# Attention and channel mix on one core: v in products of 512 columns, and a reordered start

## The chip, the cores and the metric

The kernel runs on one core of a Trainium2 chip. The time is the device time of one execution in microseconds (us), and lower is better. Engines are called TensorE (PE in the profile, PEld its weight loads), VectorE (DVE), ScalarE (ACT), GpSimd (POOL) and SyncE (SP, which here only starts DMAs).

## What is computed

For 16 batches of 256 tokens with 128 channels, all in float32, x is normalised by token and goes through causal attention with 16 heads of 64 and through a channel mix with a one-token shift; both are added to x.

```
xn = layernorm(x)
q, k, v = split(einsum('bse,ehd->bshd', xn, qkv_w) + qkv_b)
probs = softmax(where(tril, q @ k.T / sqrt(64), -0.7*max))
attn = einsum('bqhd,hde->bqe', probs @ v, out_w) + out_b
xp = xn shifted by one token
r = sigmoid((mu_r*xn + (1-mu_r)*xp) @ W_r.T)
kk = square(relu((mu_k*xn + (1-mu_k)*xp) @ W_k.T))
y = x + attn + r * (kk @ W_v.T)
```

## The kernel before

**Steps.** Each engine has its own program, and semaphores tie them together. A batch is four steps (t = 0 to 3), each for a group of four heads (two pairs). The attention of a group goes through a pipeline over steps: in step s TensorE makes its scores (`score_pair`, L413) into the banks ps_head0 to 3, DVE adds the mask and takes the row maxima (`top_head`, L658), ACT takes exp (`exp_head`, L577), DVE or POOL divides by the sum; in step s+1 TensorE transposes the probabilities (`turn_head`, L427) into the same banks and ACT (head 1) or DVE copies them out (`copy_head`, L587, L684); at the end of step s+2 TensorE multiplies by v (`pv_work`, L457) into ps_attn; in step s+3 it makes the output product (`out_work`, L357 into ps_out). The program starts at step -4, for preparation, and batch 0 begins with step 0; the middle batches are a loop, the last steps are written out in `drain`.

**Side jobs.** The projections of the running and the next batch are jobs in a table, JOBS, up to four for each step: `("qk", p)` makes q and k of pair p, `("v", n)` a quarter of the values, mix_rk and mix_v the channel mix, xT the transposes of the next batch's xn. Job i goes into the bank ps_side0 or ps_side1 in turn, and TensorE waits until the job before in that bank was copied out. The order within a step on TensorE is: scores, jobs 0 and 1, out_work, job 2, the transposes, job 3, pv_work. ACT copies the jobs out, between its exps (L552 for q and k with their bias, L557 for v).

**Precision.** Projections and output product are made as three products of rounded parts (`split_product`, L357): high by high, high by low and low by high, in float32r, which goes through in one record. Products in plain float32 (scores, probabilities by v, mix) show two records each. So a qk job is six products of 256 columns, and a v job six too: the 128 tokens of a block by 256 columns of four heads, for two blocks. The high parts are rounded copies (`upper_weights`, L541 on ACT and L642 on DVE; `split_weights`, L305 on POOL), the low parts the differences (`lower_weights`, L648 on DVE; L308 on POOL). qkv_w comes in four chunks of four heads: ACT and DVE split chunk 0, DVE chunk 1, POOL chunks 2 and 3.

**The start.** TensorE multiplies 12 times a tile of zeros (L351), then transposes xn of batch 0 (L372). ACT copies the result to xnT (L564) and then, rounded, to xnT_hi (L565); DVE makes xnT_lo = xnT - xnT_hi (L724), on which every projection waits. POOL makes x_step from xnT (L335). The bias of v enters through the output: v's bias times out_w is eight products of one column (L487) at the end of step 1, which DVE adds to out_b (L776).

**Memory.** The side banks, like every PSUM bank used here, hold 512 float32 columns. v is [128 tokens of a block, 2 blocks, 16 heads x 64] in SBUF, and only one copy of it and of qk exists, so ACT writes new values when the pv_work that read the old ones is through.

Of the kernel before, what the change touches and what calls it, by code (L numbers as in the profile page):

```python
# [5 lines left out]
ALU = mybir.AluOpType  # L6
# [19 lines left out]
GROUP_COLS = GROUP * D  # L26
# [23 lines left out]
CHUNKS = (slice(0, 4), slice(4, 8), slice(8, 12), slice(12, 16))  # L50

# [5 lines left out]
class Step:  # L57
# [14 lines left out]

    def count(self, per_batch, so_far):
        return self.turn * per_batch + (self.c // STEPS) * per_batch + so_far
# [4 lines left out]
    def groups(self):  # L79
        return self.count(STEPS, self.t + 1)  # L80

# [26 lines left out]
def build(nc, x, xT, qkv_w, qkv_b, out_w, out_b, w_r, w_k, w_v, mu_r, mu_k, outT):  # L108
    with ExitStack() as ctx:
# [67 lines left out]
        weights_in = sem("weights_in")  # L177
# [50 lines left out]
        WEIGHT_LOADS, CONSTS = 4, 5  # L228
# [30 lines left out]
        def _(sync):  # L259
            def load_weights():  # L260
                for n, heads in enumerate(CHUNKS):
                    sync.dma_start(wqkv[:, heads, :], qkv_w[:, heads, :]).then_inc(qkv_w_in[n], 16)
                sync.dma_start(wr_sb[:], w_r).then_inc(weights_in, 16)
                sync.dma_start(wk_sb[:], w_k).then_inc(weights_in, 16)
                sync.dma_start(wv_sb[:], w_v).then_inc(weights_in, 16)
                sync.dma_start(wo[:], out_w.rearrange("(c p) e -> p c e", p=P)).then_inc(weights_in, 16)
# [18 lines left out]
        def _(pool):  # L285
# [35 lines left out]
            def step_work(s):  # L321
# [18 lines left out]
                if s.number() == 2:  # L340
                    pool.wait_ge(wo_hi_done, 1)
                    pool.tensor_tensor(wo_parts[1][:], wo[:], wo_parts[0][:].bitcast(F32),
                                       ALU.subtract).then_inc(wo_split, 1)
# [4 lines left out]
        def _(pe):  # L348
            pe.wait_ge(y_free, 16)
            for _ in range(WARM_UP):  # L350
                pe.matmul(ps_attn[:, 0:P], y[:, 0:P], y[:, P:TOKENS], start=True, stop=True)  # L351
# [9 lines left out]
            def side_work(s, i):  # L361
# [5 lines left out]
                if last.has_job(n):  # L367
                    wait(pe, side_free[JOBS[last.t][n][0]], last.job(n))
                if kind == "xT":
# [11 lines left out]
                elif kind == "v":  # L381
                    group = what[0]
                    if s.number() is not None and s.number() < STEPS:
                        pe.wait_ge(weights_split[chunk_of((group + 1) * GROUP - 1)], 3)
# [444 lines left out]
```

## Time and profile before

| | us |
|---|---|
| median of 3 runs | 511.88 (511.8 to 512.62) |
| the profiled execution, its own time | 512.31 |
| its span in the profile | 510.5 |
| TensorE busy | 503.2 (99%) |
| ACT busy | 435.8 (85%) |
| DVE busy | 428.2 (84%) |
| POOL busy | 169.1 (33%) |
| moved by DMA | 8.78 MB, 17 GB/s in the mean |

The span is cut by the profiler to the first and the last instruction; times in the rows below are in microseconds from its start. A matmul that is busy may stand behind another in the pipeline, so the distance from one start to the next tells more of TensorE than the busy time of a record does. Four steps of a middle batch take about 31 us.

### The profile page before, as it was taken

What the parts mean: (1) busy time and instruction counts of PE and PEld (TensorE: products, weight loads), DVE (VectorE), ACT (ScalarE), POOL (GpSimd) and SP (SyncE); (2) the same over time, 40 slices, a digit from 0 to 9 for tenths busy, and PEclk for the clock granted to TensorE, in tenths of its full rate; (3) what the DMA queues carried; (4) which work ended last, traced back from release to release, by engine and by line L of the source; (5) the groups of instructions that cost most, each with busy time, mean ns of one, the idle gap of its engine ahead of it and who ended that gap; (6) DMA issues with size and microseconds to landing.
All of it is one profiled execution on the core that took longest, in us unless ns stands there. A gap on an engine that the chain in (4) does not pass through costs nothing.

```text
span 510.5 us, 16592 instructions
## 1 busy us (share of the span) xinstructions
PE 503.2 (99%) x4520; PEld 441.9 (87%) x4520; DVE 428.2 (84%) x2266; ACT 435.8 (85%) x1543; POOL 169.1 (33%) x346
## 2 busy tenths in 40 slices
PE   7999999999999999999999999999999999999997
PEld 7888898898898888888898888988988888988986
DVE  5798898898888988887988988988888888888876
ACT  3988988988988988988988888988889889889884
POOL 5552323323233332323323332332423323233221
PEclk9999999999999999999999999999999999999999
DMA  7000010101001010010100001010010100100000
GB/s 212 13 1 3 3 32 0 31 0 30 1 0 31 0 31 0 0 31 0 31 0 12 19 0 31 0 31 0 0 31 0 31 0 0 31 0 21 3 22 11
DMA packets 11599, 8.78 MB, mean 17 GB/s; under 512 B 1472, under 2 KB 11072, under 8 KB 11584
## 3 DMA queue, kind: packets, MB, share of 16 engines
q1 hardware_dynamic: 11008, 8.59, 5.6%
q8 instruction: 7, 0.11, 0.1%
q10 hardware_dynamic: 576, 0.01, 0.1%
q14 instruction: 8, 0.07, 0.0%
HBM read 6.50 MB, written 2.10 MB: 17 GB/s over the span
## 4 chain that ended last, share of the span: by engine, by line
PE 95%; ACT 2%; DVE 2%; issue 1%; POOL 0%; DVEq 0%; POOLq 0%
PE ps_side L357 28%; PE ps_head L413 18%; PE ps_attn L457 17%; PE ps_head L427 16%; PE ps_out L357 9%; PE ps_side L396 1%; PE ps_side L397 1%; ACT probs L577 1%; PE ps_side L400 1%; PE ps_attn L351 1%; PE ps_side L372 1%; ACT qk L552 1%; DVE scores L658 0%; PE ps_out L487 0%; ACT v L557 0%
## 5 line engine op out<-in xcount | busy, mean ns | idle before, releaser
L577 ACT ACTIVATE probs<-scores,neg_top 128x128 f32<-128x128 f32 (+1 forms) x512 | 229.4, 454 | 58.8 <-DVE neg_top L658 58.8
L317 POOL TENSOR_TENSOR probs<-probs,inv_total 128x128 f32<-128x128 f32 (+1 forms) x256 | 124.9, 509 | 297.5 <-DVE inv_total L668 297.5
L658 DVE CUSTOM_DVE_ANT_0 scores<-ps_head,mask 128x128 f32<-128x128 f32 (+1 forms) x512 | 156.9, 353 | 38.9 <-issue 38.8
L552 ACT ACTIVATE qk<-ps_side,bias 128x256 f32<-128x256 f32 x256 | 105.0, 462 | 1.9 <-PE ps_side L357 1.9
L684 DVE COPY probsT<-ps_head 128x384 f32<-128x384 f32 x191 | 97.4, 550 | 7.7 <-PE ps_head L427 4.4
L413 PE MATMUL ps_head<-qk 64*128 64x256 f32 (+1 forms) x1024 | 101.1, 337 | 0.3 <-ACT qk L552 0.3
L577 ACT ACTIVATION_READ_ACCUMULATOR probs<-scores,neg_top 128x1 f32 x512 | 100.4, 196 | 0.0
L413 PEld LDWEIGHTS ps_head<-qk 64*128 64x128 f32 x1024 | 83.2, 187 | 16.8 <-issue 10.4
L457 PE MATMUL ps_attn<-probsT,v 128*64 128x256 f32 x992 | 94.3, 332 | 0.1
L427 PE MATMUL ps_head<-ident,probs 128*128 128x128 f32 x768 | 94.3, 272 | 0.0
L457 PEld LDWEIGHTS ps_attn<-probsT,v 128*64 128x64 f32 x992 | 61.4, 136 | 30.4 <-issue 9.8
L427 PEld LDWEIGHTS ps_head<-ident,probs 128*128 128x128 f32 x768 | 86.0, 141 | 1.8 <-issue 0.2
L675 DVE TENSOR_SCALAR probs<-probs,inv_total 128x128 f32<-128x128 f32 (+1 forms) x256 | 71.7, 322 | 2.9
L357 PE MATMUL ps_side<-xnT_hi,wq_hi 128*128 128x256 f32 x128 | 42.5, 332 | 1.5 <-DVE xnT_lo L724 1.5
L658 DVE DVE_READ_ACCUMULATOR2_ANT neg_top<- 128x1 f32 x512 | 42.6, 83 | 0.0
L687 DVE TENSOR_TENSOR attnT_lo<-ps_attn,attnT_hi 128x512 fp32r<-128x512 f32 x62 | 42.5, 686 | 0.0
L668 DVE RECIPROCAL inv_total<-total 128x2 f32<-128x2 f32 x256 | 39.9, 156 | 1.3 <-ACT probs L577 1.3
L593 ACT CAST attnT_hi<-ps_attn 128x512 fp32r<-128x512 f32 x62 | 36.8, 594 | 3.3 <-PE ps_attn L457 1.3
L357 PE MATMUL ps_side<-wv_hi,xnT_hi 128*128 128x256 f32 x128 | 37.4, 292 | 1.4 <-ACT qk L552 1.4
L357 PE MATMUL ps_out<-attnT_hi,wo_hi 128*128 128x256 f32 x128 | 37.8, 296 | 0.1
L557 ACT COPY v<-ps_side 128x512 f32<-128x512 f32 x64 | 37.1, 579 | 0.0
L357 PE MATMUL ps_side<-xnT_lo,wk_hi 128*128 128x256 f32 x128 | 36.1, 282 | 0.0
(92 smaller groups left out, 844.2 us busy)
## 6 DMA issues: line engine op xcount, KB each, us to landing
x_in<-x SPq DMA_DIRECT2D x16, 128.0 KB, 2.2
x_res<-xT SPq DMA_DIRECT2D x16, 128.0 KB, 2.3
outT<-y SPq DMA_DIRECT2D x16, 128.0 KB, 1.8
wqkv<-qkv_w SPq DMA_DIRECT2D x4, 384.0 KB, 5.8
wo<-out_w SPq DMA_DIRECT2D x1, 512.0 KB, 6.7
mix_wr<-w_r SPq DMA_DIRECT2D x1, 64.0 KB, 6.2
mix_wk<-w_k SPq DMA_DIRECT2D x1, 64.0 KB, 5.8
mix_wv<-w_v SPq DMA_DIRECT2D x1, 64.0 KB, 5.6
```

The costliest lines, as they stand in the source:

```text
L317: last = pool.tensor_tensor(block_probs, block_probs, inv_total[:, k, b:b + 1].to_broadcast([P, width]), ALU.mult)
L357: mm = pe.matmul(out, weights[a], acts[b], start=first and n == 0, stop=last and n == len(parts) - 1)
L413: mm = pe.matmul(ps_head[2 * j + n][:, cols], qk[at, pair, b * P:(b + 1) * P], qk[at, pair, TOKENS:TOKENS + (b + 1) * P], start=True, stop ...
L427: mm = pe.transpose(ps_head[k][:, cols], probs[:, u.t % 2, k, cols], ident[:])
L457: mm = pe.matmul(out[at, queries], v[:, b, h * D:(h + 1) * D], probsT[:, u.t % 2, 2 * j + n, cols], start=(b == 0), stop=(b == QB - 1))
L552: last = act.activation(qk[:, p, cols], out[:, cols], ACT.Identity, bias=bias[:, n, p:p + 1])
L577: last = act.activation(probs[:, s.t % 2, k, cols], scores[:, k, cols], ACT.Exp, bias=neg_top[:, k, b:b + 1], scale=-1.0, accum_out=total[ ...
L658: last = dve.tensor_tensor_reduce(scores[:, k, cols], ps_head[k][:, cols], mask[:, cols], -D ** -0.5, HIGHEST, ALU.add, ALU.min, neg_top[: ...
L668: dve.reciprocal(inv_total[:, k, :], total[:, k, :]).then_inc(inv_done, 1)
L675: last = dve.tensor_scalar(block_probs, block_probs, inv_total[:, k, b:b + 1], None, ALU.mult)
L684: dve.tensor_copy(probsT[:, u.t % 2, k, :], ps_head[k][:, 0:CAUSAL]).then_inc(probsT_dve, 1)
L687: dve.tensor_tensor(attnT_lo[:, u.t % 2, cols], out, attnT_hi[:, u.t % 2, cols].bitcast(F32), ALU.subtract).then_inc(attnT_split, 1)
```

## The change

- A v job is now one block of 128 tokens by eight heads, 512 columns in each product, so three products where there were six. `("v", n)` is half n // 2, block n % 2. The v jobs of the second half both come in step 2, and qk 6 moves from step 2 to step 1.
- For the first input alone ACT leaves out the copy to xnT; DVE makes xnT_lo from the bank in PSUM and then copies xnT out itself; TensorE waits for that copy ahead of the next job in the bank.
- Chunk 1's high parts are made by ACT, behind xnT_hi, and no longer by DVE.
- The eight products of v's bias stand at four places in steps 0 and 1: two, three, two and one of them.
- The zeros are 10 ahead of the transposes of xn and 4 behind them.
- The load of wo goes ahead of the last chunk of qkv_w, with a semaphore of its own (wo_in).
- POOL makes wo's low part in four pieces. At the end out_work of the last group waits for attnT_lo piece by piece, and DVE's `split_attn(s2)` stands ahead of `late_work(s)` and `mix_work(s1)`.

```diff
-WARM_UP = 12
+WARM_UP = (10, 4)
+V_BIAS_PAIRS = {(0, 0): (0, 1), (0, 1): (2, 3, 4), (1, 0): (5, 6), (1, 1): (7,)}
+V_HEADS = HEADS // 2
+V_COLS = V_HEADS * D
 JOBS = ((("qk", 2), ("qk", 3), ("v", 0), ("v", 1)),
-        (("qk", 4), ("qk", 5), ("v", 2), ("mix_rk",)),
-        (("qk", 6), ("qk", 7), ("v", 3), ("xT",)),
+        (("qk", 4), ("qk", 5), ("qk", 6), ("mix_rk",)),
+        (("qk", 7), ("v", 2), ("v", 3), ("xT",)),
         (("qk", 0), ("qk", 1), ("mix_v",)))
+WO_PIECES = tuple(slice(2 * n, 2 * n + 2) for n in range(PAIRS // 2))
...
+    def first_input(self):
+        return isinstance(self.turn, int) and self.number() < 0
+    def values(self):
+        return self.count(STEPS, 2 * (self.t // 2 + 1))
...
                 for n, heads in enumerate(CHUNKS):
+                    if n == len(CHUNKS) - 1:
+                        sync.dma_start(wo[:], out_w.rearrange("(c p) e -> p c e", p=P)).then_inc(wo_in, 16)
                     sync.dma_start(wqkv[:, heads, :], qkv_w[:, heads, :]).then_inc(qkv_w_in[n], 16)
...
+            def products_of_zeros(n):
+                for _ in range(n):
+                    pe.matmul(ps_attn[:, 0:P], y[:, 0:P], y[:, P:TOKENS], start=True, stop=True)
             pe.wait_ge(y_free, 16)
-            for _ in range(WARM_UP):
-                pe.matmul(ps_attn[:, 0:P], y[:, 0:P], y[:, P:TOKENS], start=True, stop=True)
+            products_of_zeros(WARM_UP[0])
...
+                    if s.number() == -1 and JOBS[last.t][n][0] == "xT":
+                        pe.wait_ge(xnT_done, 1)
...
-                    heads = slice(group * GROUP, (group + 1) * GROUP)
-                    for b in range(QB):
-                        block_tokens = slice(b * P, (b + 1) * P)
-                        mm = split_product(out[:, b * GROUP_COLS:(b + 1) * GROUP_COLS],
-                                           (xnT_hi[:, block_tokens], xnT_lo[:, block_tokens]),
-                                           [w[:, heads, :] for w in wv])
+                    block_tokens = slice(b * P, (b + 1) * P)
+                    mm = split_product(out[:], (xnT_hi[:, block_tokens], xnT_lo[:, block_tokens]),
+                                       [w[:, heads, :] for w in wv])
...
-                    if u.number() == BATCHES * STEPS - 1:
-                        pe.wait_ge(attnT_split, u.groups() + PAIRS_PER - 1)
...
+                        if j and u.number() == BATCHES * STEPS - 1:
+                            pe.wait_ge(attnT_split, u.groups() + j)
...
+            def v_bias_work(s, n):
+                for p in V_BIAS_PAIRS.get((s.number(), n), ()):
+                    if p == 0:
+                        pe.wait_ge(wo_in, 16)
+                        pe.wait_ge(bias_in, 16)
+                    mm = pe.matmul(ps_out[:, 0:1], wo[:, p, :], bias[:, 2, p:p + 1], start=(p == 0),
+                                   stop=(p == PAIRS - 1))
...
                 out_work(s)
+                v_bias_work(s, 0)
                 side_work(s, 2)
+                v_bias_work(s, 1)
                 for k in range(GROUP):
                     turn_head(s, k)
                 side_work(s, 3)
-                if s.number() == 1:
...
+                if s.number() == -2:
+                    products_of_zeros(WARM_UP[1])
...
-                    act.copy(xnT[:, 1:], out[:, 0:TOKENS]).then_inc(xnT_done, 1)
+                    if not s.first_input():
+                        wait(act, mix_done, s.count(1, 1))
+                        wait(act, xnT_split, s.count(1, 1))
+                        act.copy(xnT[:, 1:], out[:, 0:TOKENS]).then_inc(xnT_done, 1)
                     act.copy(xnT_hi[:], out[:, 0:TOKENS]).then_inc(xnT_hi_done, 1)
...
-                if s.number() == START:
-                    upper_weights(0)
+                if s.number() in (START, -2):
+                    upper_weights(0 if s.number() == START else 1)
...
+                    if s.first_input():
+                        dve.tensor_tensor(xnT_lo[:], ps_side[1][:, 0:TOKENS], xnT_hi[:].bitcast(F32),
+                                          ALU.subtract).then_inc(xnT_split, 1)
+                        dve.wait_ge(mask_parts, 3)
+                        dve.tensor_copy(xnT[:, 1:], ps_side[1][:, 0:TOKENS]).then_inc(xnT_done, 1)
...
                 if s.number() == -1:
-                    upper_weights(1)
                     lower_weights(1)
```

TensorE's program in step 1 of batch 0, from its third job (ps_side takes it, L357 the products of the jobs, L487 the bias of v, L396 and L397 mix_rk) to the scores of step 2. Before:

```order
L357 MATMUL ps_side<-wv_hi,xnT_hi 128x256
L357 MATMUL ps_side<-wv_lo,xnT_hi 128x256
L357 MATMUL ps_side<-wv_hi,xnT_lo 128x256
L357 MATMUL ps_side<-wv_hi,xnT_hi 128x256
L357 MATMUL ps_side<-wv_lo,xnT_hi 128x256
L357 MATMUL ps_side<-wv_hi,xnT_lo 128x256
L427 MATMUL ps_head<-ident,probs 128x128 x12
L396 MATMUL ps_side<-x_mix,mix_wr 128x256
L397 MATMUL ps_side<-x_mix,mix_wk 128x256
L487 MATMUL ps_out<-bias,wo 128x1 x8
L413 MATMUL ps_head<-qk 128x256 x2
L413 MATMUL ps_head<-qk 128x128 x2
```

and with the change (L378 the products, L480 the bias, L449 the transposes, L435 the scores), from the bias products ahead of that job:

```order
L480 MATMUL ps_out<-bias,wo 128x1 x2
L378 MATMUL ps_side<-xnT_hi,wq_hi 128x256
L378 MATMUL ps_side<-xnT_lo,wq_hi 128x256
L378 MATMUL ps_side<-xnT_hi,wq_lo 128x256
L378 MATMUL ps_side<-xnT_hi,wk_hi 128x256
L378 MATMUL ps_side<-xnT_lo,wk_hi 128x256
L378 MATMUL ps_side<-xnT_hi,wk_lo 128x256
L480 MATMUL ps_out<-bias,wo 128x1
L449 MATMUL ps_head<-ident,probs 128x128 x12
L418 MATMUL ps_side<-x_mix,mix_wr 128x256
L419 MATMUL ps_side<-x_mix,mix_wk 128x256
L435 MATMUL ps_head<-qk 128x256 x2
```

The third job is q and k of pair 6 in place of values, and of the bias products three stand here, around it; before, all eight stood between mix_rk and the scores.

DVE's program from the first input's xnT_lo to the first maximum. Before:

```order
L724 TENSOR_TENSOR xnT_lo<-xnT,xnT_hi 128x256
L642 CAST wq_hi<-wqkv 128x256
L642 CAST wk_hi<-wqkv 128x256
L642 CAST wv_hi<-wqkv 128x256
L648 TENSOR_TENSOR wq_lo<-wqkv,wq_hi 128x256
L648 TENSOR_TENSOR wk_lo<-wqkv,wk_hi 128x256
L648 TENSOR_TENSOR wv_lo<-wqkv,wv_hi 128x256
L656 MEMSET clear 128x1
L658 ISA scores,neg_top<-ps_head,mask 128x128
```

and with the change (L749 xnT_lo, L752 the copy of xnT, L671 the differences):

```order
L749 TENSOR_TENSOR xnT_lo<-ps_side,xnT_hi 128x256
L752 COPY xnT<-ps_side 128x256
L671 TENSOR_TENSOR wq_lo<-wqkv,wq_hi 128x256
L671 TENSOR_TENSOR wk_lo<-wqkv,wk_hi 128x256
L671 TENSOR_TENSOR wv_lo<-wqkv,wv_hi 128x256
L679 MEMSET clear 128x1
L681 ISA scores,neg_top<-ps_head,mask 128x128
```

The three casts of chunk 1 are gone, xnT_lo reads the bank, and the copy of xnT has come in.

ACT's program from chunk 0's casts to the first exp. Before:

```order
L541 CAST wq_hi<-wqkv 128x256
L541 CAST wk_hi<-wqkv 128x256
L541 CAST wv_hi<-wqkv 128x256
L564 COPY xnT<-ps_side 128x256
L565 CAST xnT_hi<-ps_side 128x256
L552 ACTIVATE qk<-ps_side,bias 128x256 x4
```

and with the change (L571 the casts, L594 xnT_hi, L582 q and k with their bias):

```order
L571 CAST wq_hi<-wqkv 128x256
L571 CAST wk_hi<-wqkv 128x256
L571 CAST wv_hi<-wqkv 128x256
L594 CAST xnT_hi<-ps_side 128x256
L571 CAST wq_hi<-wqkv 128x256
L571 CAST wk_hi<-wqkv 128x256
L571 CAST wv_hi<-wqkv 128x256
L582 ACTIVATE qk<-ps_side,bias 128x256 x4
```

The copy of xnT is gone, and the casts of chunk 1 stand between xnT_hi and the first evacuation of q and k.

## Rows read from the trace of the kernel before

**Rows 1.** Busy us of each engine on the page, share of the span, instructions.

```profile
PE 503.2 (99%) x4520; PEld 441.9 (87%) x4520; DVE 428.2 (84%) x2266; ACT 435.8 (85%) x1543; POOL 169.1 (33%) x346
```

**Rows 2.** Waits from 200 to 324 us: engine, tile, line, releaser: us, times, longest.

```profile
PEld ps_attn L457 <- issue: 2.7, 12, 0.3
```

**Rows 3.** Timeline of TensorE (start us, us), then groups of weight loads.

```profile
205.53 0.28 PE L357 MATMUL ps_side<-wv_hi,xnT_hi 128*128 128x256 f32 x1
...
206.24 1.47 PE L427 MATMUL ps_head<-ident,probs 128*128 128x128 f32 x12
...
221.21 0.59 PE L400 MATMUL ps_side<-k_act,mix_wv 128*128 128x256 f32 x2
221.64 1.47 PE L427 MATMUL ps_head<-ident,probs 128*128 128x128 f32 x12
...
L427 PEld LDWEIGHTS ps_head<-ident,probs 128*128 128x128 f32 x768 | 86.0, 141 | 1.8 <-issue 0.2
...
L357 PEld LDWEIGHTS ps_side<-wv_hi,xnT_hi 128*128 128x128 f32 x128 | 24.1, 188 | 2.2 <-ACT qk L552 2.2
```

**Rows 4.** Timeline of the first 9 us.

```profile
1.11 5.49 PE L351 MATMUL ps_attn<-y 128*128 128x128 f32 x24 [1.11 <-POOL y L286]
...
5.05 0.60 DVE L732 TENSOR_SCALAR xn<-x_in,mean_var,rstd 128x128 f32<-128x128 f32 x2 [1.17 <-POOL rstd L328]
...
6.39 0.63 PE L372 MATMUL ps_side<-ident,xn 128*128 128x128 f32 x2
...
7.33 0.38 ACT L565 CAST xnT_hi<-ps_side 128x256 fp32r<-128x256 f32 x1
...
7.74 0.66 DVE L724 TENSOR_TENSOR xnT_lo<-xnT,xnT_hi 128x256 fp32r<-128x256 f32 x1 [0.97 <-ACT xnT_hi L565]
...
8.55 0.36 PE L357 MATMUL ps_side<-xnT_hi,wq_hi 128*128 128x256 f32 x1 [1.52 <-DVE xnT_lo L724]
```

**Rows 5.** Timeline of ACT from the end of step 1 into step 2.

```profile
209.60 0.39 ACT L569 ACTIVATE k_relu<-ps_side 128x256 f32<-128x256 f32 x1
...
211.61 0.40 ACT L577 ACTIVATE probs<-scores,neg_top 128x128 f32<-128x128 f32 x1 [0.95 <-DVE neg_top L658]
```

**Rows 6.** Timeline of DVE, weights and first maxima.

```profile
8.33 0.28 DVE L642 CAST wq_hi<-wqkv 128x256 fp32r<-128x256 f32 x1
...
11.65 0.29 DVE L658 CUSTOM_DVE_ANT_0 scores<-ps_head,mask 128x128 f32<-128x128 f32 x1
```

**Rows 7.** Waits of the first 40 us; timeline of TensorE, steps 1 to 3.

```profile
PE ps_side L357 <- ACT qk L552: 1.4, 4, 0.6
...
23.00 1.84 PE L487 MATMUL ps_out<-bias,wo 128*128 128x1 f32 x16
...
28.19 0.39 PE L357 MATMUL ps_side<-wv_hi,xnT_hi 128*128 128x256 f32 x1 [0.23 <-ACT qk L552]
...
32.07 1.58 PE L413 MATMUL ps_head<-qk 64*128 64x256 f32 x16
```

**Rows 8.** Timeline of ACT and of POOL, steps 0 to 2.

```profile
22.79 0.49 ACT L587 COPY probsT<-ps_head 128x384 f32<-128x384 f32 x1
...
24.58 1.06 ACT L612 CAST wo_hi<-wo 128x1024 fp32r<-128x1024 f32 x1
26.43 0.41 ACT L577 ACTIVATE probs<-scores,neg_top 128x128 f32<-128x128 f32 x1 [0.79 <-DVE neg_top L658]
...
18.36 0.74 POOL L308 TENSOR_TENSOR wk_lo<-wqkv,wk_hi 128x256 fp32r<-128x256 f32 x1
```

**Rows 9.** Timeline of DVE and TensorE at the end.

```profile
506.25 0.42 DVE L687 TENSOR_TENSOR attnT_lo<-ps_head,attnT_hi 128x256 fp32r<-128x256 f32 x1 [0.23 <-ACT attnT_hi L632]
...
506.42 0.28 PE L357 MATMUL ps_out<-attnT_hi,wo_lo 128*128 128x256 f32 x1
506.82 0.36 PE L357 MATMUL ps_out<-attnT_hi,wo_hi 128*128 128x256 f32 x1
```

**Rows 10.** DMA issues on the page: KB, us from issue to landing.

```profile
wo<-out_w SPq DMA_DIRECT2D x1, 512.0 KB, 6.7
```

More of the change, by code:

```diff
@@ L341, in step_work @@
                     pool.wait_ge(wo_hi_done, 1)
[L342 to L343 removed]
+                    for pairs in WO_PIECES:
+                        pool.tensor_tensor(wo_parts[1][:, pairs, :], wo[:, pairs, :],
+                                           wo_parts[0][:, pairs, :].bitcast(F32), ALU.subtract).then_inc(wo_split, 1)
             run(pool, step_work)
@@ L465, in pv_work @@
                         wait(pe, copied(k), u.copies(k))
-                    wait(pe, v_ready, u.groups())
+                    wait(pe, v_ready, u.values())
                     wait(pe, attnT_split, u.back(1).groups())
@@ L482, in step_work @@
                 side_work(s, 3)
-                if s.number() == 1:
-                    pe.wait_ge(weights_in, 16 * WEIGHT_LOADS)
-                    pe.wait_ge(bias_in, 16)
-                    for p in range(PAIRS):
-                        mm = pe.matmul(ps_out[:, 0:1], wo[:, p, :], bias[:, 2, p:p + 1],
-                                       start=(p == 0), stop=(p == PAIRS - 1))
-                    mm.then_inc(v_bias_done, 1)
+                if s.number() == -2:
+                    products_of_zeros(WARM_UP[1])
                 pv_work(s)
@@ L554, in side_work @@
                 elif kind == "v":
-                    group = what[0]
-                    wait(act, pv_done, s.count(STEPS, group + 1 - STEPS))
-                    act.copy(v[:, :, group * GROUP_COLS:(group + 1) * GROUP_COLS],
-                             out[:].rearrange("p (b c) -> p b c", b=QB)).then_inc(v_ready, 1)
+                    half, b = what[0] // QB, what[0] % QB
+                    wait(act, pv_done, s.count(STEPS, 2 * (half + 1) - STEPS))
+                    act.copy(v[:, b, half * V_COLS:(half + 1) * V_COLS], out[:]).then_inc(v_ready, 1)
                 elif kind == "xT":
-                    wait(act, mix_done, s.count(1, 1))
-                    wait(act, xnT_split, s.count(1, 1))
-                    if s.number() is not None and s.number() < 0:
-                        act.wait_ge(mask_parts, 3)
-                    act.copy(xnT[:, 1:], out[:, 0:TOKENS]).then_inc(xnT_done, 1)
+                    if not s.first_input():
+                        wait(act, mix_done, s.count(1, 1))
+                        wait(act, xnT_split, s.count(1, 1))
+                        act.copy(xnT[:, 1:], out[:, 0:TOKENS]).then_inc(xnT_done, 1)
                     act.copy(xnT_hi[:], out[:, 0:TOKENS]).then_inc(xnT_hi_done, 1)
@@ L723, in split_x @@
                     wait(dve, xnT_hi_done, s.count(1, 2))
-                    dve.tensor_tensor(xnT_lo[:], xnT[:, 1:], xnT_hi[:].bitcast(F32),
-                                      ALU.subtract).then_inc(xnT_split, 1)
+                    if s.first_input():
[3 more added lines that the diff above has]
+                        dve.tensor_copy(xnT[:, 1:], ps_side[1][:, 0:TOKENS]).then_inc(xnT_done, 1)
+                    else:
+                        dve.tensor_tensor(xnT_lo[:], xnT[:, 1:], xnT_hi[:].bitcast(F32),
+                                          ALU.subtract).then_inc(xnT_split, 1)
             def late_work(s):
```

36 lines of the change are left out of this document (17 added, 19 removed).

## The prediction

> **What bounds the kernel now.** I read the page first, then the waits of a stretch in the middle, then the timeline of one step there, then the timelines of the first 35 us and of the last five. The page's busy row has TensorE at 503.2 of 510.5 us, 99%, and ACT and DVE near 85% [rows 1]. The reader should not stop at "busy": the waits view of 124 us in the middle lists no wait of TensorE's matmuls at all, and of its weight loads two kinds like this row, of 0.3 us at most, which nothing released [rows 2]. So four batches pass there with TensorE issuing back to back: whatever leaves its stream there shortens the kernel, and a saving of ACT, DVE or POOL there is worth nothing. The start is another regime: of TensorE's idle time about 4.1 us lie before 20.3 us. 1.1 go to the first zeros, 1.5 to xnT_lo of the first input, 0.3 to the first scores, and 0.33, 0.63 and 0.24 wait for ACT's copies out of the side banks; with the 0.23 at 28.19 these are the four waits of 1.4 us of the waits view [rows 4, 7].
>
> **The products of v.** Six products of 256 columns start at 205.53 and the next operation at 206.24, so one costs 0.71/6 = 0.118 us and a pair 0.236 [rows 3]. As each has its own load, the load's share is in it. The change puts one of 512 columns in place of each pair: 24 products of a batch become 12. What one costs no row shows. An upper bound is 0.236, if everything grows with the columns. Below: a record of an fp32 product of 256 columns has 0.22 (two in 0.43, from 221.21 to 221.64, whichever part of that is overhead) [rows 3]; at half of that a 256-column product in one pass would be 0.108, so 0.010 of the 0.118 is not streaming. If that excess comes once with each product, 512 columns cost 0.226 and a pair saves 0.010; if it is the time by which the weight load (0.188 us each, one per product [rows 3]) overhangs a short stream, it vanishes and 512 columns cost 0.216, a saving of 0.020. I take the second, less a little: 0.218, a saving of 0.018, since the transposes, whose loads are 0.141 and not 0.188, start 0.108 apart (12 in 1.47, of which the last takes some 0.28 alone) and show hardly any excess [rows 3]. For the 15 later batches, 180 pairs: 180 x 0.018 = **3.2 us**, with ends at 0 and 3.6. The Trainium skill (TensorE: Matmul & The Clock Gate, Back-to-back issue gap) puts an isolated product at N/2.4 + 2.5 ns, 109 ns for 256 columns and 216 for 512. By its two figures a pair would save 2.5 ns and the batches 0.45 us, a rule that speaks against most of this term; the row has 0.118 where it has 0.109, which leaves room for a cost of the load.
>
> **The order of the jobs.** qk 6 comes a step earlier, values 2 a step later. ACT's two qk evacuations take 0.72 us where a copy of v takes 0.48 (start to next start), so ACT has 0.24 more in step 1 and 0.24 less in step 2. In the middle ACT ends step 1's relu at 209.99, and stands idle 0.95 before it can go on with the exps of step 2 [rows 5]: the 0.24 lie in that gap. qk 6 stands where values 2 stood, behind the same evacuation of the same bank, for which nothing waits in the middle [rows 2]. I cost the order at nothing in the middle. If the cover were gone, each batch would pay up to 0.24.
>
> **The first input.** Now 12 zeros (24 records) run from 1.11 to about 6.2, 0.21 apart, and the transposes begin at 6.39, though xn was there at 5.65 [rows 4]. Records of this shape would be 0.107 apart at the full clock (half of the 256-column record above), so TensorE is at 1.2 GHz here; the products from 8.55 on come 0.12 to 0.19 apart (0.21 would be the least for 256 columns at half the clock), at 2.4. With 10 zeros the queue is free at about 5.4, and xn binds: transposes at 5.9, done at 6.55 for 7.02. ACT now copies xnT first and then, at 7.33, xnT_hi, and DVE subtracts at 7.74 for 0.66 [rows 4]; later xnT_hi alone comes, at 6.58, DVE starts at 7.0 and takes 0.44 (its mean; the 0.66 ran beside POOL's x_step, which then waits). So xnT_split comes at 7.45 for 8.40. The four new zeros need 8 x 0.21 = 1.7 us from 6.3 at the low clock, less if it rises on the way (its rise lies between 6.4 and 8.7 in the rows), hence an end between 7.2 and 8.0; I take 7.65 and the first product there, **0.9 earlier** than 8.55.
>
> DVE's copy of xnT into SBUF is new behind xnT_lo (0.4, to 7.85), and with it TensorE's wait before qk 1: that one would start at 8.4, so it costs nothing. POOL's x_step moves from 7.51 to 7.9 and its weight work from 8.37 to 8.5. ACT takes the three casts of chunk 1 from DVE. DVE spent 8.33 to 9.34 on them and then 2.35 us on the three differences, and started the first maxima at 11.65 right behind, while scores were complete at about 11.45 [rows 6]. Now DVE starts the differences at 7.85 and ends by 10.2, and the scores, moved by 0.9, bind at 10.55. So **the first maxima come 1.1 us earlier**. The casts of chunk 1 need its data, which come by 8.3 at the latest since DVE did not wait for them; 3 x 0.32 then end by 9.3, before or beside the qk evacuation at 8.7, a risk of at most 0.6.
>
> **Steps 0 to 2.** From its first exp at 12.33 to the end of the copy wo_hi at 25.64 ACT goes on almost without a gap, and every wait of TensorE in that time is for ACT [rows 7, 8]. So ACT's chain sets the pace there, and it moves by 1.1. The eight bias products, 16 records in 1.84 us from 23.00 (0.11 each), leave the place before the scores of step 2, which follow at 24.8 [rows 7]. In their new places TensorE would wait for ACT anyway: 0.33 and 0.63 in step 0 take 4 and 6 records, 0.24 in step 1 takes 4; the last 2 cost 0.2 on TensorE, which is not the bound there. Their wait is for wo: issued last, at 5.12, it landed 6.7 us later, at 11.8 [rows 10]; now it goes ahead of the last chunk, and TensorE asks at about 12.5. The last chunk, now behind wo, is in by 11.8 at the latest, as all loads together were. The last chunk is wanted in step 1 by qk 6, at about 18.8: POOL finishes wk_lo of it at 19.10 now, 18.0 when moved by 1.1 [rows 8]. Then TensorE could start the scores of step 2 at 21.8, but ACT's copy of head 1, 22.79 to 23.28 now, comes at 22.4 (1.1 earlier, 0.24 later), and ACT is through with wo_hi at 25.64 - 0.86 = 24.8. It goes on at once, where it had idled 0.79 and began at 26.43: 1.65 gained [rows 8]. The third job of step 2 waits for it as before (28.19, idle 0.23) [rows 7] and so gains 1.65, and the shorter products and ACT's 0.24 of step 2 add 0.1: the scores of step 3 come at 30.3 for 32.07, **1.75 us**. Bounds: 0.3, if only the bias products pay in part, and 2.6, if ACT's work did not bind at all (1.1 + 1.5).
>
> **The end.** out_work of the last group starts at 506.82 though out_work ahead of it is through at 506.54 (506.42 + 0.12); it waited for the second piece of attnT_lo, done at 506.67 [rows 9]. With the wait before the second half only, that is **0.3 us**, at least 0.1. DVE's moved split_attn ends earlier than TensorE needs it already: nothing. POOL's wo_lo in pieces: three more starts, some 0.2 us on POOL, which is 33% busy [rows 1] and wanted for it only in step 3, behind twelve products: nothing.
>
> **Sum.** 1.75 + 3.2 + 0.3 = 5.25. The profiled execution took 512.31 (span 510.5 and 1.8 around it), the median of the runs is 511.88, 0.43 less. 512.31 - 5.25 = 507.05, and against the median **506.6 us**.
>
> **Rivals.** *A 512-column product costs what two of 256 do* (the change does not do what it says). For it: load and stream both scale on no row I have, and the excess of 0.010 may be streaming. Against: the transposes. Time 511.88 - 1.75 - 0.3 = 509.8. Chance 0.13. The figures of the Trainium skill given above come near to this case. *The clock rises late.* TensorE idles between 5.5 and 5.9 and some of the zeros are gone. The lower level through the first jobs and scores would take from 0.45 (to 8.55) up to 2.2 (half of the 4.4 us to 12); 1.6 gives 508.2. For it: these records still run at the lower level at 6.4. Against: TensorE is as busy up to 7.6 as it was up to 7.0. The Trainium skill (TensorE: Matmul & The Clock Gate, PE-mode transpose) says that transposes do not count as busy in the same way, which would lengthen this gap; no row here separates the two. Chance 0.08. *ACT's chain does not move*, because the casts of chunk 1 or the last chunk come late: 1.75 falls to 0.7, time 507.7. Chance 0.10. *Slower than before*: ACT's longer step 1. If the exps of step 2 begin late by more than the idle 0.95, turns and side banks follow, and TensorE waits in every batch. It flips at 5.25/15 = 0.35 us a batch, so ACT would have to be 1.3 late where it is 0.24; at 1.5 late, 0.55 x 15 = 8.3, time 514.9. Against it stands [rows 5]. Chance 0.02. The forecast has 0.67.
>
> **The numbers.** The forecast's own bounds: products 1.8 to 3.6, start 0.8 to 2.6, end 0.1 to 0.4, so 505.3 to 509.2, which also holds the late clock and the unmoved chain; outside are two in ten, the equal product cost above all. What a measurement can tell here is 0.2%, 1.0 us. Of the equal-cost case little reaches within that. Faster 0.94, same 0.04, slower 0.02.
>
> **What would show it.** products of wv 0.216 to 0.22 apart, 64 of each of the three kinds for 128 [rows 3]; first qk product at 7.65 and at the full clock; first maxima at 10.5; no idle time of TensorE for ACT before 16 us, the one in step 2 kept; scores of step 3 near 30.3; a batch 0.2 us shorter than the 31 us now; the waits view of the middle still without a matmul. A spacing of 0.235, or a TensorE wait in every batch, proves me wrong.

## The result and the profile after

The changed kernel takes 509.79 us in the median (509.71 to 509.9, six runs), the kernel before 512.25 beside it (511.8 to 513.25). The ratio is 0.995, with a 95% interval of 0.9937 to 0.9963: faster by 0.5%, clear of noise, and less than half of the 5.25 us that were forecast. It lies outside the range, and just where the first rival had it (509.8).

The profiled execution took 509.78 us, its span is 508.0, 2.5 less than before. First the page's busy row of the changed kernel, beside [rows 1]:

```profile
PE 502.6 (99%) x4332; PEld 427.9 (84%) x4332; DVE 427.2 (84%) x2264; ACT 434.8 (86%) x1545; POOL 168.8 (33%) x349
```

TensorE's busy share is 99% still, as it was: its records fell by 188 (192 products of v less, two more of zeros with two records each), but its busy time by 0.6 us alone. Now the waits of the changed kernel from 200 to 324 us (us in total, times, longest), beside [rows 2]:

```profile
DVE clear L679 <- PE ps_head L435: 3.6, 4, 0.9
PEld ps_head L435 <- issue: 2.9, 17, 0.2
PEld ps_attn L490 <- issue: 2.7, 12, 0.3
PEld ps_attn L490 <- DVE probsT L707: 1.5, 4, 0.4
...
PEld ps_out L378 <- DVE attnT_lo L710: 0.7, 4, 0.2
```

No matmul waits. Two kinds of waits of weight loads are new, the last two rows, of 0.4 us at most, and no matmul stands behind them: TensorE's stream is as closed as before. So the saving that is missing did not go into a wait. The timeline of TensorE in a middle batch has it (start us, us), beside [rows 3]:

```profile
210.47 0.39 PE L378 MATMUL ps_side<-wv_hi,xnT_hi 128*128 128x512 f32 x1
210.70 0.40 PE L378 MATMUL ps_side<-wv_lo,xnT_hi 128*128 128x512 f32 x1
210.94 0.39 PE L378 MATMUL ps_side<-wv_hi,xnT_lo 128*128 128x512 f32 x1
211.17 0.28 PE L378 MATMUL ps_out<-attnT_hi,wo_hi 128*128 128x256 f32 x1
```

Three products of 512 columns take 211.17 - 210.47 = 0.70 us, 0.2333 each, where two of 256 took 0.236. A pair saves 0.003, not 0.018. The start came out near the forecast. TensorE's timeline there, beside [rows 4, 7]:

```profile
1.11 4.64 PE L369 MATMUL ps_attn<-y 128*128 128x128 f32 x20 [1.11 <-POOL y L302]
5.86 0.66 PE L395 MATMUL ps_side<-ident,xn 128*128 128x128 f32 x2
6.32 1.21 PE L369 MATMUL ps_attn<-y 128*128 128x128 f32 x8
7.54 0.36 PE L378 MATMUL ps_side<-xnT_hi,wq_hi 128*128 128x256 f32 x1
...
22.66 1.58 PE L435 MATMUL ps_head<-qk 64*128 64x256 f32 x16 [0.32 <-ACT probsT L616]
...
26.54 0.50 PE L378 MATMUL ps_side<-wv_hi,xnT_hi 128*128 128x512 f32 x1 [0.69 <-ACT qk L582]
...
30.41 1.58 PE L435 MATMUL ps_head<-qk 64*128 64x256 f32 x16
```

and DVE's, beside [rows 6]:

```profile
6.97 0.42 DVE L749 TENSOR_TENSOR xnT_lo<-ps_side,xnT_hi 128x256 fp32r<-128x256 f32 x1
7.31 0.42 DVE L752 COPY xnT<-ps_side 128x256 f32<-128x256 f32 x1
...
10.60 0.06 DVE L679 MEMSET clear<- 128x1 f32 x1 [1.46 <-PE ps_head L435]
10.65 0.29 DVE L681 CUSTOM_DVE_ANT_0 scores<-ps_head,mask 128x128 f32<-128x128 f32 x1
```

The first q,k product comes at 7.54 (8.55 before), the first maxima at 10.65 (11.65), the scores of step 3 at 30.41 (32.07): 1.66 us. The first product follows the last of the four zeros, which end at 7.53 (6.32 + 1.21), and not xnT_lo, which was done at 7.39. At the end, beside [rows 9]:

```profile
504.27 0.28 PE L378 MATMUL ps_out<-attnT_hi,wo_lo 128*128 128x256 f32 x1
504.39 0.28 PE L378 MATMUL ps_out<-attnT_hi,wo_hi 128*128 128x256 f32 x1
...
504.99 0.28 PE L378 MATMUL ps_out<-attnT_hi,wo_lo 128*128 128x256 f32 x1
```

out_work of the last group follows the one ahead of it 0.12 us after its last product has started, and its last product starts at 504.99, 2.49 us earlier than the 507.48 of before. The two timelines so split the 2.49: 1.66 before step 3, 0.34 at the end (506.42 to 507.48 before, 504.27 to 504.99 now), and the 0.49 that are left for 15 batches, 0.033 each or 12 x 0.0027. The 1.66 hold for these two executions; the run with zeros in the kernel before shows that 0.67 of it is no work of the change.

### The profile page after: what moved, and what is told of

Its sections match the earlier page's. It is cut to its first block, busy times and chain, and to the rows that moved or that the text cites. A ratio compares the mean times of both kernels' runs of the same rounds, so it can differ in the third digit from the quotient of the medians.

```text
span 508.0 us, 16222 instructions
## 1 busy us (share of the span) xinstructions
PE 502.6 (99%) x4332; PEld 427.9 (84%) x4332; DVE 427.2 (84%) x2264; ACT 434.8 (86%) x1545; POOL 168.8 (33%) x349
## 4 chain that ended last, share of the span: by engine, by line
PE 94%; ACT 3%; DVE 1%; issue 1%; POOL 0%; DVEq 0%; ACTq 0%; POOLq 0%
PE ps_side L378 28%; PE ps_head L435 18%; PE ps_attn L490 17%; PE ps_head L449 16%; PE ps_out L378 9%; ACT probs L606 1%; PE ps_side L418 1%; PE ps_side L419 1%; PE ps_side L422 1%; PE ps_attn L369 1%; ACT qk L582 1%; PE ps_side L395 1%; DVE scores L681 0%; DVE probsT L707 0%; POOL probs L333 0%
## 5 line engine op out<-in xcount | busy, mean ns | idle before, releaser
L582 ACT ACTIVATE qk<-ps_side,bias 128x256 f32<-128x256 f32 x256 | 105.0, 462 | 0.6 <-PE ps_side L378 0.6
L435 PE MATMUL ps_head<-qk 64*128 64x256 f32 (+1 forms) x1024 | 101.1, 337 | 0.6 <-ACT probsT L616 0.3
L435 PEld LDWEIGHTS ps_head<-qk 64*128 64x128 f32 x1024 | 83.3, 187 | 17.6 <-issue 10.8
L449 PE MATMUL ps_head<-ident,probs 128*128 128x128 f32 x768 | 94.3, 273 | 0.0
L449 PEld LDWEIGHTS ps_head<-ident,probs 128*128 128x128 f32 x768 | 87.2, 141 | 6.0 <-issue 0.2
L378 PE MATMUL ps_side<-xnT_hi,wq_hi 128*128 128x256 f32 x128 | 42.6, 333 | 0.0
L378 PE MATMUL ps_out<-attnT_hi,wo_hi 128*128 128x256 f32 x128 | 37.7, 294 | 0.0
L378 PE MATMUL ps_side<-xnT_lo,wk_hi 128*128 128x256 f32 x128 | 36.1, 282 | 0.0
L378 PE MATMUL ps_side<-xnT_hi,wk_hi 128*128 128x256 f32 x128 | 36.0, 281 | 0.0
```

The lines of the kernel that those rows point to most:

```text
L378: mm = pe.matmul(out, weights[a], acts[b], start=first and n == 0, stop=last and n == len(parts) - 1)
L435: mm = pe.matmul(ps_head[2 * j + n][:, cols], qk[at, pair, b * P:(b + 1) * P], qk[at, pair, TOKENS:TOKENS + (b + 1) * P], start=True, stop ...
L449: mm = pe.transpose(ps_head[k][:, cols], probs[:, u.t % 2, k, cols], ident[:])
L582: last = act.activation(qk[:, p, cols], out[:, cols], ACT.Identity, bias=bias[:, n, p:p + 1])
```

## The experiments

The changes below are made to the changed kernel, unless it is said otherwise, and a time is the median of the runs. The kernel before had medians of 511.88 to 512.86 us in the series beside them, so the times are compared with the 509.79 of the changed kernel and the traces with its trace. The changed kernel itself is not in these series; the lowest run of the kernel before is 511.5 to 511.8 in each of them, so a difference of 0.3 us between two medians needs its trace to be believed.

**Products of 256 columns in the new order.** Each long product of v split again.

```diff
-mm = split_product(out[:], (xnT_hi[:, block_tokens], xnT_lo[:, block_tokens]),
-                   [w[:, heads, :] for w in wv])
+for first in (heads.start, heads.start + GROUP):
+    at = (first - heads.start) * D
+    mm = split_product(out[:, at:at + GROUP * D], (xnT_hi[:, block_tokens], xnT_lo[:, block_tokens]),
+                       [w[:, first:first + GROUP, :] for w in wv])
```

> The changed kernel with each 512-column product of v split again into two of 256 columns; the order of jobs and all else stay. Theory (a float32r product costs 0.003 us and 0.115 us for each 256 columns, 0.1183 and 0.2335 in the traces): 192 pairs x 0.003 = 0.6 us longer, about 510.3 us. Rival (the 512-column products saved the forecast 3.2 us and a new wait somewhere gave 2.7 of it back): well over 2 us longer if the wait stays, or, if the wait came with the long products, no change, 509.8.

510.34 us (510.08 to 510.44), 0.55 more. That is 192 pairs at 0.0029. TensorE's timeline of this kernel, the scores of step 3 and the last product of each of the last two groups:

```profile
30.23 1.58 PE L437 MATMUL ps_head<-qk 64*128 64x256 f32 x16
...
504.59 0.28 PE L378 MATMUL ps_out<-attnT_hi,wo_lo 128*128 128x256 f32 x1
...
505.30 0.28 PE L378 MATMUL ps_out<-attnT_hi,wo_lo 128*128 128x256 f32 x1
```

From the scores of step 3 to the last product it takes 505.30 - 30.23 = 475.07 us, and the changed kernel 504.99 - 30.41 = 474.58: 0.49 less. With short products and the new order it is 504.59 - 30.23 = 474.36 to the last product of the group ahead, and in the kernel before 506.42 - 32.07 = 474.35: the new order costs nothing in the batches. The long products are worth half a microsecond, and nothing that they brought eats the rest.

**The price of a product by itself.** Rows of products behind the last one, in a bank that is free, with the other engines nearly done: the one shown, the same with 256 and with 128 columns, then six plain float32 ones (wr_sb and wk_sb by qk) with 512 and six with 256 columns, and twelve of the first kind again.

```diff
 out_work(s3)
+for n in range(12):
+    pe.matmul(spare[:], (xnT_hi, xnT_lo)[n % 2][:, 0:P], wv[0][:, 0:8, :], start=True, stop=True)
...
```

> The changed kernel with rows of products added behind the last one, into a free bank that nobody reads (outputs unchanged), when ACT, DVE and POOL are through: twelve float32r products of 512 columns, twelve of 256, twelve of 128, six plain float32 of 512, six of 256, twelve float32r of 512 again, each with its own weight load. Theory (the price goes by the columns, in the product itself): 0.2335 us for 512, 0.118 for 256, and below that the weight load may bind, 0.06 to 0.12 for 128; float32 0.43 a record for 512 and 0.215 for 256. Rival (0.416 ns a column is what the array takes and other engines' accesses slow it in the kernel): 0.216 for 512 and 0.11 for 256 here. The span grows by about 17 us.

TensorE's timeline at the end of that kernel: the first and last of twelve with 512 columns, of twelve with 256, the second and the last of twelve with 128, then two of the plain float32 ones, where x2 stands for the two records of a product, and the second and the last of the second twelve with 512:

```profile
504.90 0.39 PE L559 MATMUL ps_side<-wv_hi,xnT_hi 128*128 128x512 f32 x1
...
507.46 0.39 PE L559 MATMUL ps_side<-wv_hi,xnT_lo 128*128 128x512 f32 x1
507.70 0.28 PE L561 MATMUL ps_side<-wv_hi,xnT_hi 128*128 128x256 f32 x1
...
508.98 0.28 PE L561 MATMUL ps_side<-wv_hi,xnT_lo 128*128 128x256 f32 x1
...
509.16 0.27 PE L563 MATMUL ps_side<-wv_hi,xnT_lo 128*128 128x128 f32 x1
...
510.27 0.28 PE L563 MATMUL ps_side<-wv_hi,xnT_lo 128*128 128x128 f32 x1
...
511.29 1.02 PE L565 MATMUL ps_side<-qk,mix_wk 128*128 128x512 f32 x2
512.15 1.02 PE L565 MATMUL ps_side<-qk,mix_wr 128*128 128x512 f32 x2
...
518.41 0.40 PE L569 MATMUL ps_side<-wv_hi,xnT_lo 128*128 128x512 f32 x1
...
520.74 0.39 PE L569 MATMUL ps_side<-wv_hi,xnT_lo 128*128 128x512 f32 x1
```

512 columns: (507.46 - 504.90)/11 = 0.233. 256: (508.98 - 507.70)/11 = 0.116. 128: (510.27 - 509.16)/10 = 0.111. Float32 with 512: 0.86 for two records, 0.43 each. In the first twelve DVE still makes its last y (0.48 us from 505.10); in the second twelve no engine but TensorE is at work, and 512 columns cost (520.74 - 518.41)/10 = 0.233 again, what they cost in the kernel: the rival (other engines slow the stream) is out. Note 128 columns: 0.111, hardly less than 256 columns cost. There something else binds, and it is the load of the weights, as the next run shows.

**Half of the weights.** The same with 64 columns of weights, and 384 columns with 128.

```diff
+for cols in (512, 256, 128):
+    for n in range(12):
+        pe.matmul(spare[0:D, 0:cols], (xnT_hi, xnT_lo)[n % 2][:, 0:D], wv[0][:, 0:cols // D, :],
+                  start=True, stop=True)
...
```

> The changed kernel with float32r products added behind the last one, as in the stream above: twelve each of 512, 256 and 128 columns with only 64 columns of weights, then twelve of 384 columns with 128. Theory (the 8 to 9% above 0.4167 ns a column belong to the moving float32r columns and not to the load): 0.2335 and 0.117 again, 384 at 0.175, and 128 columns, no longer held by the load, at 0.06. Rival (the load of 128 weight columns in the background slows the stream): 0.22 or less for 512 with half the weights.

TensorE's timeline at the end (second and last product of 512 columns, first and last of 256 and of 128 with 64 columns of weights, second and last of 384 columns with 128):

```profile
505.06 0.39 PE L560 MATMUL ps_side<-wv_hi,xnT_lo 128*64 128x512 f32 x1
...
507.37 0.39 PE L560 MATMUL ps_side<-wv_hi,xnT_lo 128*64 128x512 f32 x1
507.60 0.28 PE L560 MATMUL ps_side<-wv_hi,xnT_hi 128*64 128x256 f32 x1
...
508.91 0.28 PE L560 MATMUL ps_side<-wv_hi,xnT_lo 128*64 128x256 f32 x1
509.03 0.22 PE L560 MATMUL ps_side<-wv_hi,xnT_hi 128*64 128x128 f32 x1
...
509.70 0.22 PE L560 MATMUL ps_side<-wv_hi,xnT_lo 128*64 128x128 f32 x1
...
509.98 0.33 PE L563 MATMUL ps_side<-wv_hi,xnT_lo 128*128 128x384 f32 x1
...
511.72 0.34 PE L563 MATMUL ps_side<-wv_hi,xnT_lo 128*128 128x384 f32 x1
```

512 columns: (507.37 - 505.06)/10 = 0.231. 256: 1.31/11 = 0.119. 128: 0.67/11 = 0.061. 384: (511.72 - 509.98)/10 = 0.174. Half the load leaves 512 and 256 columns where they were, and frees 128 columns from 0.111 to 0.061. So the float32r stream costs 0.061, 0.118, 0.174 and 0.233 for 128 to 512 columns, a line of about 0.057 for 128 columns with some 0.003 on top; the load of 128 weight columns takes 0.111 and is hidden from 256 columns on. The excess, which I gave to the load, belongs to the columns: float32r pays 0.057/128 = 0.45 ns for each, while plain float32 pays 0.43/1024 = 0.42 ns, if each of its records passes the 512 columns twice, as the prediction took it. Why a float32r column costs more is open.

**The old order of jobs, with long products.**

```diff
-(("qk", 4), ("qk", 5), ("qk", 6), ("mix_rk",)),
-(("qk", 7), ("v", 2), ("v", 3), ("xT",)),
+(("qk", 4), ("qk", 5), ("v", 2), ("mix_rk",)),
+(("qk", 6), ("qk", 7), ("v", 3), ("xT",)),
```

> The changed kernel with the table of jobs as before (values 2 in step 1, values 3 and q,k of pair 6 in step 2), still with 512-column products. Theory: the second half of v may be overwritten only after the products by v of the batch before at the end of step 1, so ACT stands at the copy of values 2 until then, and head 1's copy, the last exp and relu come 1 to 2 us late in every batch: 15 batches at 1 to 1.5, 525 to 532 us. Rival (the order is free, ACT has time enough): 509.8 us.

528.59 us, 18.8 more, 1.25 a batch. ACT's timeline in a middle batch of it, with what ended the idle time in brackets:

```profile
214.46 0.59 ACT L588 COPY v<-ps_side 128x512 f32<-128x512 f32 x1 [2.39 <-PE ps_attn L490]
214.94 0.48 ACT L616 COPY probsT<-ps_head 128x384 f32<-128x384 f32 x1
```

and TensorE's there:

```profile
212.84 1.52 PE L490 MATMUL ps_attn<-probsT,v 128*64 128x256 f32 x16
215.57 1.58 PE L435 MATMUL ps_head<-qk 64*128 64x256 f32 x16 [1.21 <-ACT probsT L616]
```

ACT stands 2.39 us until the products by v of step 1 are through, at 214.4, since the second half of v is read until then; behind it wait head 1's copy, and for that TensorE, 1.21 us. The move of q,k of pair 6 by itself gains nothing, as the 474.36 and 474.35 us above show, but without it the v jobs of 512 columns (one block by eight heads) cost 18.8 us.

**The bias products together again**, at the end of step 1.

```diff
-V_BIAS_PAIRS = {(0, 0): (0, 1), (0, 1): (2, 3, 4), (1, 0): (5, 6), (1, 1): (7,)}
+V_BIAS_PAIRS = {(1, 2): tuple(range(PAIRS))}
...
 side_work(s, 3)
+v_bias_work(s, 2)
```

> The changed kernel with the eight bias products of v together again at the end of step 1. Theory: they stand between mix_rk and the scores of step 2, where TensorE waits only 0.32 us for ACT's copy of head 1, so the scores come some 1.4 us later; ACT is busy with wo_hi until 24.73 us, so of these about 0.7 to 1.1 remain: 510.5 to 510.9 us. Rival (ACT's chain alone sets the start and the place of the bias is worth nothing): 509.8 us.

510.34 us (510.3 to 510.48), 0.55 more. TensorE's timeline: the eight products, the scores behind them, and the job that waits for ACT in step 2:

```profile
22.00 1.84 PE L480 MATMUL ps_out<-bias,wo 128*128 128x1 f32 x16
23.77 1.58 PE L435 MATMUL ps_head<-qk 64*128 64x256 f32 x16
...
27.18 0.50 PE L378 MATMUL ps_side<-wv_hi,xnT_hi 128*128 128x512 f32 x1 [0.23 <-ACT qk L583]
```

The scores of step 2 come at 23.77 instead of 22.66, 1.1 later; the wait of the third job of step 2 shrinks from 0.69 to 0.23, and it starts at 27.18 instead of 26.54. So of 1.1 us only 0.6 arrive, as in the changed kernel ACT was busy with wo_hi until 24.73.

**wo's high part by POOL.** This follows from that wait: ACT's copy of wo stands in the chain, and POOL is idle at that time.

```diff
-act.wait_ge(wo_in, 16)
-act.copy(wo_parts[0][:], wo[:]).then_inc(wo_hi_done, 1)
...
+if s.number() == 1:
+    pool.wait_ge(wo_in, 16)
+    pool.tensor_copy(wo_parts[0][:], wo[:]).then_inc(wo_hi_done, 1)
```

> The changed kernel with wo's high part made by POOL in step 1, where it is idle from 21.8 to 24.4 us, and no longer by ACT behind relu. Theory (ACT's chain holds the start of step 2): ACT can begin the exps of step 2 at 24.2 us, when DVE has the maxima, instead of 24.73, so TensorE's wait of 0.69 for q,k of pair 7 shrinks by 0.5: 509.3 us. Rival (POOL's cast of 1024 columns, 1.4 to 1.6 us, delays its next norm, or its port slows DVE): 509.8 us or more.

509.25 us (509.07 to 509.43), 0.54 less than the changed kernel and below all of its runs; ratio to the kernel before 0.9935 (0.9921 to 0.9948). ACT's timeline, its relu and the first exp of step 2:

```profile
23.22 0.39 ACT L601 ACTIVATE k_relu<-ps_side 128x256 f32<-128x256 f32 x1
23.97 0.40 ACT L609 ACTIVATE probs<-scores,neg_top 128x128 f32<-128x128 f32 x1 [0.36 <-DVE neg_top L681]
```

That exp now waits for DVE's maxima, where in the changed kernel it stood behind the copy of wo, and it starts at 23.97 instead of 24.73. From the scores of step 2 to those of step 3 it is 29.61 - 22.33 = 7.28 us, for 30.41 - 22.66 = 7.75 in the changed kernel: 0.47 of the 0.54. It is the fastest version of this study.

**The first input by ACT**, as in the kernel before.

```diff
-if not s.first_input():
+if s.first_input():
+    act.wait_ge(mask_parts, 3)
+    act.copy(xnT[:, 1:], out[:, 0:TOKENS]).then_inc(xnT_done, 1)
+else:
...
-dve.tensor_tensor(xnT_lo[:], ps_side[1][:, 0:TOKENS], ...)
...
-dve.tensor_copy(xnT[:, 1:], ps_side[1][:, 0:TOKENS]).then_inc(xnT_done, 1)
+dve.tensor_tensor(xnT_lo[:], xnT[:, 1:], ...)
```

> The changed kernel with the first input as before: ACT copies xnT and then makes xnT_hi, DVE subtracts from SBUF and copies nothing. Theory: the first q,k product waits for xnT_lo alone (7.54 us in the changed kernel's trace), so everything up to the scores of step 3 comes 0.3 us later: 510.1 us. Rival (the four zeros, or DVE's weight work, would bind just behind): 509.8 us.

510.13 us (510.02 to 510.51), 0.34 more: the theory's size. In its trace the first product comes at 7.79 for 7.54 and the scores of step 3 at 30.66 for 30.41, 0.25 later.

**Chunk 1's casts by DVE.**

```diff
-if s.number() in (START, -2):
+if s.number() == START:
...
+dve.tensor_copy(w[0][:, CHUNKS[1], :], wqkv[:, CHUNKS[1], n * D:(n + 1) * D]).then_inc(hi_ready[1], 1)
 lower_weights(1)
```

> The changed kernel with chunk 1's high parts made by DVE again, behind its copy of xnT. Theory from the changed kernel's trace: DVE was through with the differences at 9.1 us and idle 1.46 until the scores; three casts add 1.0 to 1.3, so the casts alone gain nothing, 509.8 us, and at most 0.3 where POOL's work makes DVE's slower. Rival (the casts on DVE were what held the first maxima at 11.65 us, and would do so again): first maxima 0.9 later, 510.5 us or more.

509.8 us (509.61 to 510.04): no difference. DVE was through with chunk 1 at 10.2 us and then waited 0.49 for the scores. Once xnT_lo is early, the casts are off the path.

**The zeros.** `WARM_UP = (12, 0)` and `(10, 0)` for `(10, 4)`.

> The changed kernel with 12 zeros ahead of the transposes and none behind, as before. Theory: the queue of zeros holds the transposes until 6.39 us instead of 5.86, and all up to the scores of step 3 comes 0.5 later: 510.3 us, first q,k product at 8.05. Rival (not the zeros but xn or ACT's chain binds): 509.8 us.

> The changed kernel with 10 zeros and none behind the transposes. Theory A (the four zeros behind are not needed, the clock rises at the same time without them): first product at 7.54 and 509.8 us. Theory B (with TensorE idle from 6.5 to 7.5 the clock stays at 1.2 GHz through the first products, which then come 0.21 us or more apart): 0.5 to 2 us longer.

With 12 and none behind: 509.69 us (509.57 to 509.91), no difference, and theory's 0.5 is missed. In that trace the 24 records of zeros end at 5.89 us and the transposes start at 5.90, not 6.39, since from 5.0 us on the records of zeros come closer together than 0.21; the clock does not rise at the same time in each execution. With 10 and none behind: 509.67, 509.81, 509.86, 510.73 and 511.07 us. The profiled execution was the one of 511.07, and its windows read (us, then busy us and instructions of PE, PEld, DVE, ACT, POOL, then the granted clock, the DMA share and GB/s):

```profile
5.00:7.70 2.70, 0.57 (x5) 0.26 (x3) 2.20 (x7) 2.04 (x7) 0.09 (x1) 1.00 0.64 215
7.80:11.20 3.40, 3.40 (x16) 3.09 (x18) 1.48 (x4) 1.61 (x5) 2.31 (x5) 0.50 1.11 345
11.20:14.00 2.80, 2.80 (x31) 2.60 (x27) 2.11 (x19) 1.54 (x7) 1.55 (x3) 1.00 0.33 93
```

TensorE worked 0.57 of 2.7 us before 7.7, and from 7.8 to 11.2 the granted clock is 0.50: 16 records in 3.40 us, 0.21 apart instead of 0.118, and the scores of step 3 come at 31.70 instead of 30.41. Over the whole execution the mean granted clock was 0.997 in the runs of 511.07 and 510.73 us and 1.000 in the other three. So both theories hold, each in some executions: the four zeros cost 0.1 us at most (the first product stands behind them until 7.54, and comes at 7.44 without them in the trace with 12 and none) and save 1.3 us where the clock would fall. In the 41 runs of kernels with 10 and 4 zeros no mean clock is below 0.999.

**The same zeros in the kernel before.**

```diff
 side_work(s, 3)
+if s.number() == -2:
+    for _ in range(4):
+        pe.matmul(ps_attn[:, 0:P], y[:, 0:P], y[:, P:TOKENS], start=True, stop=True)
```

> The kernel before, with four products of zeros added behind the first transposes (8 records), nothing else. The runs of the kernel before spread over 511.64 to 513.25 us, those of the changed kernel over 509.7 to 509.9. Theory (in some executions the clock falls or stays low while TensorE waits for xnT_lo, as in the run with zeros 10 and 0, and these are the slower runs of before): the runs above 512.4 us go, median near 511.9 to 512.1, spread below 0.5 us. Rival (the spread has another cause, such as the rise of the clock before the transposes or the loads): the spread stays at 1 us or more.

511.7 us in the median of 11 runs (511.56 to 512.27) beside 511.88 of the kernel before (15 runs, 511.5 to 513.24, three of them above 512.7). No run above 512.3 is left, and the spread is 0.7, not below 0.5. With three such runs in fifteen, none in eleven could also be chance, so it is not shown by this run alone. The granted clocks speak for it: of 44 runs of the kernel before in these series, seven have a mean clock of 0.996 or 0.997, and these are just the seven of 512.9 to 513.24 us; the other 37, at 0.999 or 1.000, lie between 511.5 and 512.86. None of the eleven with zeros is below 0.999. When in those seven the clock fell no trace shows.

TensorE's timeline of this kernel, its transposes and the scores of step 3:

```profile
5.96 0.38 PE L372 MATMUL ps_side<-ident,xn 128*128 128x128 f32 x2
...
31.40 1.58 PE L413 MATMUL ps_head<-qk 64*128 64x256 f32 x16
```

The transposes stand ahead of the new zeros and behind the same 12 as in the kernel before. But the 24 records of these 12 take 5.02 us here and 5.49 in the trace of the kernel before, so the clock rose earlier: the transposes start at 5.96 and not 6.39, and the scores of step 3 come at 31.40 and not 32.07. So 0.67 of the 1.66 us between the two traces of the start is the time at which the clock rose in the one of the kernel before. Against 31.40 the changed kernel gains 0.99.

**The end as before.**

```diff
+if u.number() == BATCHES * STEPS - 1:
+    pe.wait_ge(attnT_split, u.groups() + PAIRS_PER - 1)
...
-split_attn(s2)
 late_work(s)
 mix_work(s1)
+split_attn(s2)
```

> The changed kernel with the end as before: out_work of the last group waits for both pieces of attnT_lo at once, and DVE's split_attn comes behind late_work and mix_work. Theory: 0.3 us longer, 510.1 us. Rival (something else ended the last stretch): 509.8 us.

510.26 us (510.0 to 510.44), 0.47 more in the medians. In the traces out_work of the last group starts 0.40 after the one ahead of it is at its last product, for 0.12; the 0.28 of this are the theory's; the rest of the 0.47 no trace shows, and it may be scatter.

## Why the forecast was too high

- **The products of v**, the largest term, failed: 3.2 us forecast, 0.5 in the trace and 0.55 by the run that undoes it. The step that failed is the choice inside the bounds. I took the 0.010 by which a 256-column product exceeds half of a float32 record as time of the weight load that a longer stream would cover, and reasoned from the transposes, whose load is shorter and which show no such excess. But they are plain float32, and it is the float32r columns that cost more. The lower end of this term, 0, was nearly right, and the range, which took it at 1.8 or more, left that end out. The first rival (two of 256 cost what one of 512 does) had the mechanism. That its 509.8 meets 509.79 so closely is in part luck: it has 2.05 us of saving, from 511.88, and 2.46 were measured, from 512.25. It had 0.13 and should have had about as much as the forecast, since nothing in the rows told load and column apart.
- The Trainium skill (TensorE: Matmul & The Clock Gate, Back-to-back issue gap) has by its formula for an isolated product 109 and 216 ns for 256 and 512 columns. Both are too small for float32r here, 0.118 and 0.233 us, yet what it says of their difference, 2.5 ns, is what the pair saved, 2.7 to 2.9. Its small fixed part was a better guide than my reading of the excess.
- **The start** was forecast at 1.75 and measured at 1.66 between the two traces, but this is in part luck. I took the trace of before as the rule, and in it the clock rose late: I expected the queue of 12 zeros to hold the transposes until 6.39. Where the clock rises early they are no hindrance, and 0.67 of the 1.66 is that. Against the trace of the kernel before in which it rose early (the run with zeros in it) the change brings 0.99. The parts undone by themselves: xnT_lo from PSUM 0.34, the bias 0.55 (forecast as the step from 1.1 to 1.65, 0.55). The casts were named as part of what moves the maxima; undone, they change nothing, since the early xnT_lo leaves DVE time.
- The sum has the same fault a second time: its terms are read from an execution of 512.31 us and taken off the median of 511.88. The 0.43 between them are of the size by which the late clock held the transposes (6.39 for 5.96), which the term of the start already takes off.
- **The order** was costed at nothing in the batches, and so it is. What the prediction did not say is that the jobs of 512 columns need it: 18.8 us.
- **The late clock**, a rival of 0.08, did not happen in the changed kernel; without the four zeros two of five runs have the lower mean clock, and the trace of one shows the fall. Its price, 1.3 us for one fall, is near the 1.6 that I took.
- **The end**: 0.3 forecast, 0.34 in the traces.
- The parts undone one by one give 0.55 + 0.34 + 0.55 + 0.47 = 1.9 us of the 2.46. The lowest runs of the two kernels, 511.8 and 509.71, are 2.09 apart. The rest lies in the times at which the clock rises and falls in the kernel before, whose median was between 511.88 and 512.86 from series to series; how much of it the new zeros give back in the median no run shows.

## What to carry to other kernels

When two products are joined into one, the gain is the fixed part of a product's price, and that must be taken from products of the same type at two lengths; a difference to another type says nothing of it. Where the trace has only one length, the proportional price deserves as large a chance as any saving. And a short idle time of TensorE right after its warm-up may cost the full clock for microseconds: a few products of zeros in it cost next to nothing. And a wait that one trace shows at the start need not be there in the next execution: read a second trace before it becomes a term.

## What was not expected of the hardware

- A float32r product costs 0.061, 0.118, 0.174 and 0.233 us for 128, 256, 384 and 512 columns, 0.45 ns a column, at a granted clock of 1.00; a record of plain float32 has 0.43 us for 512 columns.
- Products of 128 float32r columns come 0.111 us apart with 128 columns of weights and 0.061 with 64; from 256 columns on the load of the weights does not show.
- The clock can fall again a few microseconds after it has risen. In the run with 10 zeros and none behind it was at 0.50 from 7.8 to 11.2 us, after TensorE had been idle from about 5.2 to 5.9 and from 6.3 to 7.7. In the trace of the changed kernel, with the four zeros between the transposes and the first product, it is 1.00 in the same stretch.
- The granted clock of the profile reads 1.00 from the start of the span, though the first records of zeros are 0.21 us apart, twice what they need later. So the first rise is read from the spacing of the records.
